# A graph layer, linear attention and a ternary FFN in one kernel: first weights in four parts, edge words later, one FFN step moved

## The chip, the cores and the metric

The kernel runs on one core of a Trainium2 chip. Its engines work side by side and wait for each other by semaphores: TensorE (PE; its weight loads are PEld), VectorE (DVE), ScalarE (ACT), GpSimd (POOL), and SyncE (SP), which here issues the DMAs. The metric is the device time of one execution in microseconds; lower is better.

## The reference

The inputs are 1250 nodes of 512 features, 20000 edges (source, target; sorted by target), and the weights. Cut to what is computed:

```python
xn = layernorm(x)
# graph layer
msg_sum = segment_sum(xn[src], dst, num_segments=1250)
neigh = msg_sum / maximum(deg, 1.0)[:, None]
h = xn @ W_self + neigh @ W_neigh + b
h = where(h >= 0, h, 0.01 * h)
gnn = h / maximum(sqrt(sum(h * h, axis=1)), 1e-12)
# linear attention, 8 heads of 64
q, k, v = split(xn @ w_qkv)
qf, kf = elu(q) + 1.0, elu(k) + 1.0
kv = einsum('bhnd,bhne->bhde', kf, v)
z = einsum('bhnd,bhd->bhn', qf, kf.sum(axis=2))
mix = (einsum('bhnd,bhde->bhne', qf, kv) / (z[..., None] + 1e-6)) @ w_proj + b_proj
x = x + gnn + mix
# FFN; a weight is rounded to -1, 0, 1 times the mean magnitude of its group of 128
gate, up = bitlinear(layernorm(x), w_gate), bitlinear(layernorm(x), w_up)
out = x + bitlinear(silu(gate) * up, w_down)
```

## The kernel before

The nodes lie in ten tiles of 128 (the last has 98 rows). There is no loop at run time but in the edge counting; every engine has its own list of instructions, written out by hand, and semaphores order them. Most products are made of parts: a matrix is kept as a high part (`..._h`, rounded by ScalarE) and a low part (`..._l`, the difference, from VectorE or GpSimd), and `product` (L1232) makes three matmuls per block of 128 rows, so twelve for 128x512 by 512x512.

Stages, in the order of TensorE's list:
- K and V (steps s = 0 to 12): transposes of the normed tile s (`xn`, by VectorE) into `xnT_h` and `xnT_l`; for tile s-2 the K product and the V product; ScalarE's exp and VectorE's `k_feature`; for tile s-3 the sum of K features by V (`kv_accumulate`, L1252). Six weight blocks of 512x512 (K_, V_, Q_, PROJ_, NEIGH_, SELF_) pass through two raw buffers `raw_w` and three pairs `w_h`, `w_l`. ScalarE's `w_high` (L566) and the low half of a block are one instruction of 128x2048 each. The low halves of K and V are VectorE's (L875 to L878), those of the other four GpSimd's (`w_low`, L498). VectorE takes the layer-norm statistics of the tiles in three groups of 2, 4 and 4 (`stats_of`, L832); ScalarE's `std` and VectorE's `one_over_std` close each.
- Query (s = 0 to 11) and projection (s = 12 to 21). `q_rows(s)` waits for the feature of s-2 (`q_feature`, L980: a `tensor_scalar` and one more on VectorE, after ScalarE's exp). `attend(i)` at s = i + 5, `divide(i)` (the two `rz` instructions and one more) and the transposes of y at s = i + 7, the projection and VectorE's `add_mix` (L1005, into `x_sb`) at s = i + 12. Meanwhile the edges are prepared: `windows_out` (L927) packs, for 40 windows of 32 targets, the first chunk and the number of rounds into words in SBUF; VectorE reads them into registers, two words in each of s = 2 to 11 (`load_word`, L362), TensorE one in each of s = 5 to 14 (`load_rounds`).
- Counting: VectorE makes one-hot tiles `lo_hot` and `key_hot` of a window's edges, its head two windows ahead and its tail in a loop of as many rounds as the words say; TensorE multiplies them (L1340). Windows 0, 1 and 2 follow the projections of tiles 4, 7 and 9. VectorE writes the tail of window 0 in s = 15.
- Neighbour, self and message products, the second norm, and the rounding of the FFN weights by ScalarE beside them.
- FFN. `STEPS` lists 36 steps (j, c): block j of 128 hidden features, chunk c of 512, 384 or 354 nodes. A full step (j < 11) has twelve groups of matmuls, for gate, up and, of block j-1, down (`SLOTS`); the last three, (11, c), only the four down ones. A group's PSUM bank is emptied by ScalarE (g0, u0, d0, d2) or VectorE; for d0 and d2 GpSimd adds ScalarE's copy to `accT`. GpSimd also makes gate times up (`hidden`, L542) and the low half of it (`hidden_low`, L535), which the down groups of the same chunk a block later need. A group waits for the one seven before it to be emptied. At the end SP sends `accT` to the output in twelve DMAs, for each chunk and each block of 128 features one (L473).

## Time and profile before

| | |
|---|---|
| median of 3 runs | 503.92 us (503.81 to 504.52) |
| the profiled execution | 503.6 us, of which the span is 501.8 us |
| busy, of the span: PE, PEld | 465.8 us (93%), 382.3 us (76%) |
| busy, of the span: DVE, ACT, POOL | 407.7 us (81%), 308.8 us (62%), 202.7 us (40%) |
| chain that ended last, by engine | PE 79%, DVE 8%, ACT 3%, issue 3%, POOL 3%, DVEq 2%, DMA 1% |
| its largest line | L1237, the matmuls of `product`, 29% |

A timeline row gives start and length in us; with "x2" the length is that of the whole group, and what stands in brackets is the engine's idle time before it and whose end is taken to have ended it. Lengths overlap a little, as an engine starts one instruction while the last one drains. "issue" is time in which an engine waited for nothing that the profile shows; register loads and branches fall under it. Spans on GpSimd are rough. The chain by engine says where the end is decided: nearly always by TensorE's own work, and else by the engine that it waits for at that moment. So a saving counts where TensorE stands still or behind its last matmul.

### The profile page before, as it was taken

What the parts mean: (1) busy time and instruction counts of PE and PEld (TensorE: products, weight loads), DVE (VectorE), ACT (ScalarE), POOL (GpSimd) and SP (SyncE); (2) the same over time, 40 slices, a digit from 0 to 9 for tenths busy, and PEclk for the clock granted to TensorE, in tenths of its full rate; (3) what the DMA queues carried; (4) which work ended last, traced back from release to release, by engine and by line L of the source; (5) the groups of instructions that cost most, each with busy time, mean ns of one, the idle gap of its engine ahead of it and who ended that gap; (6) DMA issues with size and microseconds to landing.
All of it is one profiled execution on the core that took longest, in us unless ns stands there. A gap on an engine that the chain in (4) does not pass through costs nothing.

```text
span 501.8 us, 9022 instructions
## 1 busy us (share of the span) xinstructions
PE 465.8 (93%) x2516; PEld 382.3 (76%) x2516; DVE 407.7 (81%) x951; ACT 308.8 (62%) x742; POOL 202.7 (40%) x176
## 2 busy tenths in 40 slices
PE   1998999699897999989999999999999999999993
PEld 1787888489773667757777777776999999999992
DVE  4849735766786599976888888869999999999993
ACT  5185665522343547876766667348787777788772
POOL 1009400700400000000233322313799999999996
PEclk9999999999997999999999999999999999999998
DMA  8954442200022313333232220301111111010005
GB/s 326 379 183 137 142 120 65 84 1 2 0 86 63 79 61 97 100 118 88 64 87 75 65 65 24 75 22 33 32 33 32 33 33 31 13 26 8 0 3 204
DMA packets 47047, 38.71 MB, mean 77 GB/s; under 512 B 19598, under 2 KB 36270, under 8 KB 46992
## 3 DMA queue, kind: packets, MB, share of 16 engines
q1 hardware_dynamic: 46992, 38.06, 25.1%
q8 instruction: 24, 0.39, 0.3%
q14 instruction: 31, 0.25, 0.1%
HBM read 26.84 MB, written 6.89 MB: 67 GB/s over the span
## 4 chain that ended last, share of the span: by engine, by line
PE 79%; DVE 8%; ACT 3%; issue 3%; POOL 3%; DVEq 2%; DMA 1%; POOLq 0%; SPq 0%; ACTq 0%
PE ps L1237 29%; PE ps L1497 18%; PE ps L1413 10%; PE ps L1513 8%; PE ps L1340 6%; PE ps L1417 2%; PE ps L1229 2%; DVE key_hot L1022 2%; DVE ex L984 2%; ACT w_h L570 1%; POOL accT L551 1%; PE ps L1252 1%; DMA raw_w<-in_L_mix_w_qkv 1%; PE ps L1328 1%; DVE ex L857 1%
## 5 line engine op out<-in xcount | busy, mean ns | idle before, releaser
L1497 PE MATMUL ps<-xnT_h,t_w 128*128 128x384 f32 (+2 forms) x264 | 94.1, 357 | 1.0 <-DVE gate_s L1174 0.9
L1497 PE MATMUL ps<-xnT_l,t_w 128*128 128x384 f32 (+2 forms) x264 | 92.7, 352 | 0.0
L551 POOL TENSOR_TENSOR accT<-down_s,accT 128x512 f32<-128x512 f32 (+2 forms) x66 | 71.5, 1087 | 10.1 <-ACT down_s L762 9.0
L527 POOL TENSOR_TENSOR kf<-kf,b_bc 128x512 f32<-128x512 f32 x8 | 10.6, 1320 | 152.5 <-ACT kf L703 152.5
L1237 PE MATMUL ps<-w_h,xnT_h 128*128 128x512 f32 (+1 forms) x160 | 66.9, 418 | 4.3 <-DVE w_l L877 4.1
L1022 DVE TENSOR_SCALAR key_hot<-iota,edge 125x320 f16<-125x320 f16 x244 | 69.7, 327 | 0.1
L1018 DVE TENSOR_TENSOR lo_hot<-iota,edge 125x256 f16<-125x256 f16 x122 | 53.5, 438 | 16.8 <-PE ps L1340 9.3
L1237 PE MATMUL ps<-w_l,xnT_h 128*128 128x512 f32 (+1 forms) x160 | 64.3, 402 | 0.0
L1174 DVE SCALAR_TENSOR_TENSOR gate_s<-ps,sc,gate_s 128x512 f32<-128x512 f32 (+2 forms) x99 | 63.7, 644 | 0.6
L1237 PE MATMUL ps<-w_h,xnT_l 128*128 128x512 f32 (+1 forms) x160 | 63.8, 399 | 0.0
L1174 DVE SCALAR_TENSOR_TENSOR up_s<-ps,sc,up_s 128x512 f32<-128x512 f32 (+2 forms) x99 | 63.6, 642 | 0.0
L661 ACT ACTIVATE raw_f<-raw_f,round_c,rinv 128x128 f32<-128x128 f32 x132 | 54.0, 481 | 2.9 <-DMA raw_f<-in_L_ffn_w_gate 1.6
L1497 PEld LDWEIGHTS ps<-xnT_h,t_w 128*128 128x128 f32 x264 | 49.7, 188 | 6.9 <-DVE gate_s L1174 1.2
L762 ACT ACTIVATE down_s<-ps,sc 128x512 f32<-128x512 f32 (+2 forms) x66 | 39.8, 607 | 20.7 <-PE ps L1513 17.1
L1497 PEld LDWEIGHTS ps<-xnT_l,t_w 128*128 128x128 f32 x264 | 49.8, 188 | 3.7
L1340 PE MATMUL ps<-key_hot,lo_hot 125*128 125x320 f16 x244 | 44.5, 308 | 8.0 <-DVE key_hot L1022 7.9
L1513 PE MATMUL ps<-hT_h,t_d 128*128 128x512 f32 (+2 forms) x132 | 46.7, 354 | 1.3 <-issue 1.3
L500 POOL TENSOR_TENSOR w_l<-raw_w,w_h 128x2048 fp32r<-128x2048 f32 x4 | 18.5, 4647 | 70.9 <-ACT w_h L570 70.9
L1513 PE MATMUL ps<-hT_l,t_d 128*128 128x512 f32 (+2 forms) x132 | 46.6, 353 | 0.0
L1174 DVE SCALAR_TENSOR_TENSOR accT<-ps,sc,accT 128x512 f32<-128x512 f32 (+2 forms) x66 | 42.2, 643 | 1.7 <-PE ps L1513 1.6
L542 POOL TENSOR_TENSOR up_s<-gate_s,up_s 128x512 f32<-128x512 f32 (+2 forms) x33 | 35.9, 1089 | 18.3 <-DVE up_s L1174 18.3
L1413 PE MATMUL ps<-pn_h,cnt_h 128*128 128x512 f32 (+1 forms) x100 | 41.6, 416 | 0.0
(163 smaller groups left out, 1021.9 us busy)
## 6 DMA issues: line engine op xcount, KB each, us to landing
raw_w<-in_L_mix_w_qkv SPq DMA_DIRECT2D x3, 1024.0 KB, 6.1
piece<-in_L_ffn_w_gate SPq DMA_DIRECT2D x11, 256.0 KB, 4.7
piece<-in_L_ffn_w_up SPq DMA_DIRECT2D x11, 256.0 KB, 4.3
piece<-in_L_ffn_w_down SPq DMA_DIRECT2D x11, 256.0 KB, 3.3
raw_f<-in_L_ffn_w_gate SPq DMA_DIRECT2D x11, 256.0 KB, 2.7
raw_f<-in_L_ffn_w_up SPq DMA_DIRECT2D x11, 256.0 KB, 2.9
...
```

Source lines behind the costliest of these rows:

```text
L542: pool.tensor_tensor(up_s[:, t % 3, 0:w], gate_s[:, t % 2, 0:w], up_s[:, t % 3, 0:w], ALU.mult).then_inc(hid_ready, 1)
L551: pool.tensor_tensor(acc_rows(t, slot), down_s[:, (add_turn(t, slot) - 1) % 3, 0:c1 - c0], acc_rows(t, slot), ALU.add).then_inc(added, 1)
L661: last = act.activation(raw_f[:, u % 3, c, :], raw_f[:, u % 3, c, :], ACT.Identity, bias=round_c[:, 0:1], scale=rinv[:, KC * u + c:KC * u ...
L762: act.activation(dest, group_rows(t, slot), ACT.Copy, scale=scale_of(t, slot)).then_inc(act_ev, 1)
L1018: dve.tensor_tensor(lo_hot[0:UK, m:m + PAIR, :], iota[0:UK, 0:P].unsqueeze(1).to_broadcast([UK, PAIR, P]), edge[0:UK, 0, bass.ds(c, PAIR)] ...
L1022: last = dve.tensor_scalar(key_hot[0:UK, m + n, :], iota[0:UK, :], float(w * KEYS), edge[0:UK, 1, bass.ds(c + n, 1)], ALU.add, ALU.is_equal)
L1174: dve.scalar_tensor_tensor(out=dest, in0=group_rows(t, slot), scalar=scale_of(t, slot), in1=dest, op0=ALU.mult, op1=ALU.add).then_inc(dve_ ...
L1237: last = pe.matmul(out_, lhs(ql), rhs(qr), start=(n == 0), stop=(n == 3 * len(pairs) - 1))
L1340: last = pe.matmul(ps[:, bank, 0:KEYS], lo_hot[0:UK, m + n, :], key_hot[0:UK, m + n, :], start=False, stop=False, skip_group_check=True)
L1413: pe.matmul(ps[0:ROWS[d], msg_bank(d), :], cnt[ql][d % CNT_PAIRS][0:ROWS[s], s, 0:ROWS[d]], pn[qr][0:ROWS[s], s, :], start=start, stop=Fal ...
L1497: last = pe.matmul(group_rows(t, slot), t_w[:, j % 3, n, part, :], xnT[q][:, n, c0:c1], start=(q == 0), stop=(q == 1))
L1513: last = pe.matmul(group_rows(t, slot), t_d[(j - 1) % 3][:, n, :], hT[q][(j - 1) % 3][:, c0:c1], start=(q == 0), stop=(q == 1))
```

## The change

1. K and V are loaded in four DMAs of 256 KB each (128 rows of the weight), each with its own semaphore. ScalarE rounds them in four instructions each. The low half of K is four instructions of VectorE, two of them ahead of the first `xnT_l`; the low half of V is four of GpSimd, ahead of all its other blocks. The K and V product of tile 0 waits for each part by itself. All other low halves on GpSimd are four instructions as well. The statistics groups are 2, 2 and 6 tiles, and the loads of x are cut to match.
2. `windows_out` stands in s = 6 instead of 1, VectorE's word loads in s = 7 to 16 instead of 2 to 11, TensorE's in s = 7 to 16 instead of 5 to 14, with the wait for `e_reg` there.
3. Steps (10, 2) and (11, 0) change places. In (11, 1) and (11, 2) VectorE empties all four groups; ScalarE and GpSimd do nothing there. The output goes out in six DMAs of two feature blocks each, the last one from ScalarE's queue.

```diff
-        X_LOADS = [(0, 2), (2, 6), (6, NT - 1), (NT - 1, NT)]
-        STAT_GROUPS = [(0, 2), (2, 6), (6, NT)]
+        X_LOADS = [(0, 2), (2, 4), (4, NT - 1), (NT - 1, NT)]
+        STAT_GROUPS = [(0, 2), (2, 4), (4, NT)]
...
+        STEPS[CH * FT - 1:CH * FT + 1] = [STEPS[CH * FT], STEPS[CH * FT - 1]]
...
+        ACT_SLOTS = [("g0", "u0", "d0", "d2") if j < FT else ("d0", "d2") if c == 0 else () for j, c in STEPS]
+        DVE_SLOTS = [[slot for slot in SLOTS[t] if slot not in ACT_SLOTS[t]] for t in range(len(STEPS))]
...
+        WORDS_AT = 6
...
+        def out_chunk(eng, c, n0, n1):
...
+            eng.dma_start(outT.rearrange("(n p) s -> p n s", p=P)[:, n0:n1, c0:c1], accT[:, n0:n1, c0:c1]
+                          ).then_inc(out_done, 16)
...
-            load_w(K_)
-            load_w(V_)
+            for blk in (K_, V_):
+                rows = W_BLOCKS[blk].rearrange("(k p) n -> p k n", p=P)
+                for k in range(KC):
+                    sp.dma_start(raw_w[:, blk, k], rows[:, k]).then_inc(first_in[blk][k], 16)
...
+            for c in range(CH):
+                out_chunk(sp, c, 0, KC // 2)
+                if c < CH - 1:
+                    out_chunk(sp, c, KC // 2, KC)
...
+            for k in range(KC):
+                pool.wait_ge(kv_high, KC + k + 1)
+                pool.tensor_tensor(w_of(V_, 1)[:, k, :], raw_w[:, V_, k], w_of(V_, 0)[:, k, :].bitcast(F32),
+                                   ALU.subtract).then_inc(v_low, 1)
...
             def w_low(blk):
-                pool.wait_ge(wh_ready, blk + 1)
-                pool.tensor_tensor(w_of(blk, 1)[:, :, :], raw_w[:, blk % 2], w_of(blk, 0)[:, :, :].bitcast(F32),
-                                   ALU.subtract).then_inc(w_ready, 1)
+                pool.wait_ge(wh_ready, blk - 1)
+                for k in range(KC):
+                    last = pool.tensor_tensor(w_of(blk, 1)[:, k, :], raw_w[:, blk % 2, k],
+                                              w_of(blk, 0)[:, k, :].bitcast(F32), ALU.subtract)
+                last.then_inc(w_ready, 1)
...
+            def first_high(blk):
+                for k in range(KC):
+                    act.wait_ge(first_in[blk][k], 16)
+                    act.activation(w_of(blk, 0)[:, k, :], raw_w[:, blk, k], ACT.Copy).then_inc(kv_high, 1)
...
+            for k in range(2):
+                k_low_of(k)
             low_T(0, th_ready, xnT, xnT_ready)
+            for k in range(2, KC):
+                k_low_of(k)
             low_T(1, th_ready, xnT, xnT_ready)
-            for blk in (K_, V_):
-                dve.wait_ge(wh_ready, blk + 1)
-                dve.tensor_tensor(w_of(blk, 1)[:, :, :], raw_w[:, blk], w_of(blk, 0)[:, :, :].bitcast(F32),
-                                  ALU.subtract).then_inc(wkv_ready, 1)
...
-                    if s == 1:
-                        windows_out()
...
-                    if 2 <= s:
-                        words.extend(load_word(dve, n) for n in range(2 * (s - 2), 2 * (s - 1)))
+                if s == WORDS_AT:
+                    windows_out()
+                if WORDS_AT < s <= WORDS_AT + NT:
+                    words.extend(load_word(dve, n) for n in range(2 * (s - WORDS_AT - 1), 2 * (s - WORDS_AT)))
...
+                    if parts is not None:
+                        pe.wait_ge(parts, k + 1)
...
-                    rounds.append(load_rounds(pe, s - ATT_LAG))
+                if s == WORDS_AT + 1:
+                    pe.wait_ge(e_reg, 1)
+                if WORDS_AT < s <= WORDS_AT + NT:
+                    rounds.append(load_rounds(pe, s - WORDS_AT - 1))
```

The first place is VectorE's list at the start, from its second `xn`; before:

```order
L851 TENSOR_SCALAR xn<-x_sb,mv,rstd 128x512
L865 TENSOR_TENSOR xnT_l<-ps,xnT_h 128x4x128 [waits th_ready] x2
L877 TENSOR_TENSOR w_l_54<-raw_w,w_h_53 128x2048 [waits wh_ready]
L877 TENSOR_TENSOR w_l_56<-raw_w,w_h_55 128x2048 [waits wh_ready]
L838 BN_STATS stats<-x_sb 128x6 [waits x_in1]
```

and now:

```order
L883 TENSOR_SCALAR xn<-x_sb,mv,rstd 128x512
L907 TENSOR_TENSOR w_l_54<-raw_w,w_h_53 128x512 [waits kv_high] x2
L897 TENSOR_TENSOR xnT_l<-ps,xnT_h 128x4x128 [waits th_ready]
L907 TENSOR_TENSOR w_l_54<-raw_w,w_h_53 128x512 [waits kv_high] x2
L897 TENSOR_TENSOR xnT_l<-ps,xnT_h 128x4x128 [waits th_ready]
L870 BN_STATS stats<-x_sb 128x6 [waits x_in1]
```

Each of VectorE's two large instructions was behind both `xnT_l`. Now half of K's stands ahead of the first, and V's is gone from this engine.

The second place is VectorE's list where step 12 ends and step 13 begins with `divide` of tile 8; before:

```order
L995 TENSOR_TENSOR xn<-ps,rz 128x512 [waits yt_done,dve_step]
L865 TENSOR_TENSOR yT_l<-ps,yT_h 128x4x128 [waits yh_ready]
L1005 TENSOR_TENSOR x_sb<-ps,x_sb 128x512 [waits mix_done,xb_ready]
L991 TENSOR_SCALAR rz<-ps 128x8 [waits att_done]
L992 RECIPROCAL rz<-rz 128x8 [waits dve_step]
```

and now (`wreg` holds the words):

```order
L1032 TENSOR_TENSOR xn<-ps,rz 128x512 [waits yt_done,dve_step]
L897 TENSOR_TENSOR yT_l<-ps,yT_h 128x4x128 [waits yh_ready]
L1042 TENSOR_TENSOR x_sb<-ps,x_sb 128x512 [waits mix_done,xb_ready]
L371 TENSOR_LOAD wreg
L371 ISA x2
L371 TENSOR_LOAD wreg
L371 ISA x2
L1028 TENSOR_SCALAR rz<-ps 128x8 [waits att_done]
L1029 RECIPROCAL rz<-rz 128x8 [waits dve_step]
```

Two register loads have come in between `x_sb` and `rz`; the same stands in steps 12 and 14 to 16.

The third place is GpSimd's list at the end, from the gate-up product of step (10, 1); before:

```order
L542 TENSOR_TENSOR up_s<-gate_s,up_s 128x384 [waits dve_ev,silu_ready]
L551 TENSOR_TENSOR accT<-down_s,accT 128x354 [waits added,act_ev]
L535 TENSOR_TENSOR hT_l_83<-up_s,hT_h_80 128x384 [waits hh_ready]
L551 TENSOR_TENSOR accT<-down_s,accT 128x354 [waits added,act_ev]
L542 TENSOR_TENSOR up_s<-gate_s,up_s 128x354 [waits dve_ev,silu_ready]
L551 TENSOR_TENSOR accT<-down_s,accT 128x512 [waits added,act_ev]
L535 TENSOR_TENSOR hT_l_83<-up_s,hT_h_80 128x354 [waits hh_ready]
L551 TENSOR_TENSOR accT<-down_s,accT 128x512 [waits added,act_ev]
L551 TENSOR_TENSOR accT<-down_s,accT 128x384 [waits added,act_ev] x2
L551 TENSOR_TENSOR accT<-down_s,accT 128x354 [waits added,act_ev] x2
```

and now:

```order
L565 TENSOR_TENSOR up_s<-gate_s,up_s 128x384 [waits dve_ev,silu_ready]
L574 TENSOR_TENSOR accT<-down_s,accT 128x512 [waits added,act_ev]
L558 TENSOR_TENSOR hT_l_83<-up_s,hT_h_80 128x384 [waits hh_ready]
L574 TENSOR_TENSOR accT<-down_s,accT 128x512 [waits added,act_ev]
L574 TENSOR_TENSOR accT<-down_s,accT 128x354 [waits added,act_ev] x2
L565 TENSOR_TENSOR up_s<-gate_s,up_s 128x354 [waits dve_ev,silu_ready]
L558 TENSOR_TENSOR hT_l_83<-up_s,hT_h_80 128x354 [waits hh_ready]
```

The two additions of 512 nodes (step (11, 0)) now stand ahead of the last product `up_s` and the last `hT_l`, and the four additions behind those are gone. TensorE's list moves in the same way: after (10, 1) the four groups of (11, 0), then the twelve of (10, 2), then (11, 1) and (11, 2).

## Rows read from the trace of the kernel before

**Rows 1.** Timeline, start: start us, length us, engine, line, tiles [idle <-releaser].

```profile
7.01 1.91 ACT L570 ACTIVATE w_h<-raw_w 128x2048 fp32r<-128x2048 f32 x1 [0.89 <-DMA raw_w<-in_L_mix_w_qkv]
...
9.44 1.29 DVE L865 TENSOR_TENSOR xnT_l<-ps,xnT_h 128x512 fp32r<-128x512 f32 x2 [2.09 <-ACT xnT_h L588]
10.64 4.48 DVE L877 TENSOR_TENSOR w_l<-raw_w,w_h 128x2048 fp32r<-128x2048 f32 x2
```

**Rows 2.** The chain that ended last, at the start: start us, us, what.

```profile
13.07 8.48 PE ps L1237 x24
21.99 5.55 PE ps L1237 x24
```

**Rows 3.** Timeline of VectorE and TensorE, last statistics to first K feature.

```profile
22.14 0.18 DVE L839 BATCH_NORM_AGGREGATE mv<-stats 128x2 f32<-128x6 f32 x1
...
22.93 0.18 DVE L839 BATCH_NORM_AGGREGATE mv<-stats 98x2 f32<-98x6 f32 x1
...
26.34 0.69 DVE L860 SCALAR_TENSOR_TENSOR kf<-ps,ex 128x512 f32<-128x512 f32 x1
...
27.81 1.06 PE L1252 MATMUL ps<-vx,kf 128*128 128x130 f32 x8
```

**Rows 4.** Timeline of VectorE, TensorE, GpSimd, then TensorE's waits of 88:160.

```profile
37.81 4.46 DVE L857 TENSOR_SCALAR ex<-ex 128x512 f32<-128x512 f32 x1 [1.14 <-ACT ex L596]
...
43.05 1.16 PE L1252 MATMUL ps<-vx,kf 128*128 128x130 f32 x8 [1.32 <-DVE kf L860]
...
89.76 9.31 POOL L500 TENSOR_TENSOR w_l<-raw_w,w_h 128x2048 fp32r<-128x2048 f32 x2 [2.34 <-ACT w_h L570]
...
91.99 2.64 DVE L984 TENSOR_SCALAR ex<-ex 128x512 f32<-128x512 f32 x1 [3.44 <-ACT ex L635]
...
95.27 4.08 DVE L984 TENSOR_SCALAR ex<-ex 128x512 f32<-128x512 f32 x1
...
PE ps L1237 <- DVE qfT L985: 4.3, 2, 2.6
```

**Rows 5.** Timeline of VectorE and TensorE in the query and projection stages.

```profile
111.10 0.17 DVE L991 TENSOR_SCALAR rz<-ps 128x8 f32<-128x8 f32 x1 [0.56 <-issue]
...
122.00 0.17 DVE L991 TENSOR_SCALAR rz<-ps 128x8 f32<-128x8 f32 x1 [0.87 <-issue]
...
129.70 1.13 PE L1328 MATMUL ps<-kvb,qfT 128*128 128x130 f32 x8 [1.62 <-DVE xn L995]
...
138.23 0.69 DVE L1005 TENSOR_TENSOR x_sb<-ps,x_sb 128x512 f32<-128x512 f32 x1 [1.01 <-PE ps L1237]
...
145.56 0.69 DVE L1005 TENSOR_TENSOR x_sb<-ps,x_sb 128x512 f32<-128x512 f32 x1 [0.77 <-PE ps L1237]
...
150.69 0.45 PE L1340 MATMUL ps<-key_hot,lo_hot 125*128 125x320 f16 x2 [0.89 <-DVE key_hot L1022]
```

**Rows 6.** By stretch: PE, PEld, DVE, ACT, POOL busy; PEclk, DMA share, GB/s.

```profile
160.00:162.00 2.00, 2.00 (x6) 1.52 (x6) 0.00 (x0) 2.00 (x6) 0.00 (x0) 0.50 0.36 91
164.00:166.00 2.00, 2.00 (x10) 1.62 (x9) 0.13 (x1) 2.00 (x5) 0.00 (x0) 1.00 0.33 108
```

**Rows 7.** Timeline of GpSimd, VectorE and the SP queue at the end.

```profile
484.01 1.29 POOL L535 TENSOR_TENSOR hT_l<-up_s,hT_h 128x512 fp32r<-128x512 f32 x1
...
486.24 1.01 POOL L542 TENSOR_TENSOR up_s<-gate_s,up_s 128x384 f32<-128x384 f32 x1
...
488.49 0.57 DVE L1174 SCALAR_TENSOR_TENSOR accT<-ps,sc,accT 128x354 f32<-128x354 f32 x1
...
493.06 4.98 POOL L551 TENSOR_TENSOR accT<-down_s,accT 128x512 f32<-128x512 f32 x5
...
492.25 6.92 SPq L473 DMA_DIRECT2D out<-accT  x12
```

**Rows 8.** The same view by stretch, of the last microseconds.

```profile
498.00:499.00 1.00, 0.00 (x0) 0.00 (x0) 0.00 (x0) 0.00 (x0) 0.04 (x1) 0.50 1.02 367
500.50:501.00 0.50, 0.00 (x0) 0.00 (x0) 0.00 (x0) 0.00 (x0) 0.00 (x0) 0.50 0.42 136
```

More of the change, by code:

```diff
@@ L174, in gnn_mix_ffn_kernel @@
         raw_in = [sem(f"raw_in{s}") for s in range(2)]
+        first_in = [[sem(f"first_in{blk}_{k}") for k in range(KC)] for blk in range(2)]
         bias_in = sem("bias_in")
@@ L185, in gnn_mix_ffn_kernel @@
         wh_ready = sem("wh_ready")
-        wkv_ready = sem("wkv_ready")
+        kv_high, k_low, v_low = sem("kv_high"), sem("k_low"), sem("v_low")
         w_ready = sem("w_ready")
@@ L298, in act_turn, with is_full, full_of @@
         def act_turn(t, slot):
[L300 to L302 removed]
+            return turn_in(ACT_SLOTS, t, slot) + 1
         def dve_turn(t, slot):
[L306 to L308 removed]
+            return turn_in(DVE_SLOTS, t, slot) + 1
         def add_turn(t, slot):
[L312 removed]
+            return turn_in(ADD_SLOTS, t, slot) + 1
         def slot_of(n):
[L316 to L319 removed]
+            t = 0
+            while n >= len(SLOTS[t]):
+                n -= len(SLOTS[t])
+                t += 1
+            return t, SLOTS[t][n]
+        def is_full(t):
+            return 0 <= t < len(STEPS) and STEPS[t][0] < FT
+        def full_of(t):
+            return sum(j < FT for j, c in STEPS[:t])
         def group_rows(t, slot):
@@ L421, in _ @@
                 if blk < 4:
-                    sp.wait_ge(wkv_ready, blk - 1)
+                    sp.wait_ge((k_low, v_low)[blk - 2], KC)
                 else:
@@ L1230, in transposes, with product @@
                 return last
-            def product(out_, pairs):
+            def product(out_, pairs, parts=None):
                 n = 0
-                for lhs, rhs in pairs:
+                for k, (lhs, rhs) in enumerate(pairs):
+                    if parts is not None:
+                        pe.wait_ge(parts, k + 1)
                     for ql, qr in PASSES:
@@ L1239, in product, with node_rows @@
                 return last
-            def node_rows(i, blk, bank, left=xnT):
+            def node_rows(i, blk, bank, left=xnT, parts=None):
                 return product(ps[0:ROWS[i], bank, :],
                                [(lambda q, k=k: left[q][:, k, cols(i)], lambda q, k=k: w_of(blk, q)[:, k, :])
-                                for k in range(KC)])
+                                for k in range(KC)], parts)
             def kv_accumulate(i):
@@ L1286, in _ @@
                     pe.wait_ge(xnT_ready, i + 1)
-                    if i == 0:
-                        pe.wait_ge(wkv_ready, 1)
                     if i >= 2:
                         pe.wait_ge(kf_ready, i - 1)
-                    node_rows(i, K_, K_BANK + i % 2).then_inc(k_done, 1)
-                    if i == 0:
-                        pe.wait_ge(wkv_ready, 2)
+                    node_rows(i, K_, K_BANK + i % 2, parts=k_low if i == 0 else None).then_inc(k_done, 1)
                     if i >= 2:
                         pe.wait_ge(v_ready, i - 1)
-                    last = node_rows(i, V_, V_BANK + i % 2)
+                    last = node_rows(i, V_, V_BANK + i % 2, parts=v_low if i == 0 else None)
                     last.then_inc(v_done, 1)
@@ L1323, in attend @@
                     pe.wait_ge(kvb_ready, 2)
-                    pe.wait_ge(e_reg, 1)
                 if i >= 2:
```

117 lines of the change are left out of this document (59 added, 58 removed).

## The prediction

> **What bounds the kernel now.** I read the page first: TensorE has work for all but 36 us of the span (the table above), so what can be won lies in those and in what follows its last matmul. Then the timeline of each engine at the places where TensorE stands. Four of them lie where the change works. (a) At the start the first K product starts at 13.07, released by VectorE's low half of K, the first of the two `w_l` of 10.64 [rows 1, 2]. (b) Two `tensor_scalar` of VectorE in the query stage take 2.64 and 4.08 us, and end when the first and the second of GpSimd's two 128x2048 subtractions (9.31 us together) end; one of 4.46 us stands at 37.81 beside the subtraction for Q [rows 4]. Alone such an instruction takes about 0.4. TensorE waits 1.3 us for the first and 4.3 us for the other two. (c) In the query stage VectorE stands still for 0.56 to 0.87 us before `rz`, where it loads two edge words, though what `rz` waits for is long done; TensorE waits for VectorE at 129.70 and, at the first count window, at 150.69 [rows 5]. (d) At the end GpSimd ends its five additions at 498.04, the twelve output DMAs go out one after another, and bytes flow until about 500.7 [rows 7, 8].
>
> Sums are made against the profiled execution: 503.6 us, of which 501.8 are the span. The median before is 503.92, so I add 0.3 at the end.
>
> **Start: K and V in four parts.** The bytes come no sooner: K lands at 6.99 either way. New is what follows. ScalarE rounds part k as it lands. One 2048-wide `w_h` takes 1.91 us, with 0.89 idle before it [rows 1], so four 512-wide ones take about 0.5 each: 6.15 to 8.15, instead of 7.01 to 8.92. Its first `xnT_h` copy can so start at 8.15. VectorE has a free stretch of 2.09 us before `xnT_l` at 9.44 [rows 1]. The first two `k_low` pieces go in there: a quarter of 2.24 us is 0.56, plus some 0.06 of start, so until 8.5. `xnT_l` 0 is then computed from 8.75 to 9.44, and TensorE starts at about 9.55: 13.07 - 9.55 = 3.5 us earlier. Pieces 2 and 3 are ready at 10.0 and 10.5, and TensorE needs the third after six matmuls, over 2 us after its start (24 take 8.48 at first [rows 2]). V's low halves are now GpSimd's: its 128x512 subtraction costs 1.29 [rows 7], so from about 10.4 in four steps to 15.6 (16.1 if VectorE takes the port in between). TensorE wants the last V part after its 21st matmul, near 17.0: covered, with 0.9 us to spare. The first 24 matmuls take 8.48 us where 24 later ones take 5.55 [rows 2]; I keep the 8.48 for the new start too.
>
> What is late next is VectorE's and ScalarE's chain to the first K feature. Statistics now come in groups of two and six tiles, at 0.8 us a tile (22.14 to 22.93 [rows 3]). Two tiles: 11.35 (when that part of x lands behind K and V) to 12.95. Two `xn`, stalled by GpSimd's V pieces, until 15 to 16.4. Six tiles: until 20 to 21.2. From the last statistic to the first K feature it took 27.03 - 23.11 = 3.9 us [rows 3]: ready between 23.9 and 25.1. TensorE asks for it at 27.81 - 3.5 = 24.3. So of the 3.5 us between 2.8 and 3.5 are kept. Taken: **-3.0** (bounds -1.0, should the six-tile group run 2 us later still, and -4.0, should the fast matmuls come earlier).
>
> Here the Trainium skill speaks against the edit twice. "SBUF — State Buffer", section "Who interferes with whom", says that a VectorE instruction with two SBUF inputs and a GpSimd one that reads SBUF lock each other out for the whole instruction. In the trace of before no two-input VectorE instruction stands beside a GpSimd one at the start; by that rule `k_low` 3 and the first `v_low` would hold each other up for up to 0.6 us, within the slack above. The same page's summary wants one DMA rather than several where the transfer is the bound; the twelve output DMAs of 177 to 256 KB move 367 GB/s [rows 8], so the row bears no cost for parts of 256 KB. By the page K would be later, and that is the third rival below.
>
> **GpSimd's subtractions in four pieces.** A VectorE instruction that meets one now waits for a quarter: at most 1.3 instead of 4.6. The price on GpSimd is 4 x 1.29 - 4.65 = 0.5 us a block; nobody waits for these blocks (PROJ is wanted by TensorE's first projection, some 35 us after it is done). The stall at 37.81 shrinks from 4.46 to about 1.2, so the feature is done near 39.7, and TensorE wants it at 41.7: the whole wait of 1.3 us before 43.05 goes, **-1.3** (-0.9 to -1.4). In the query stage `ex` 0 is wanted at 91.99; the piece then running ends by 92.3, the feature by 93.3, and TensorE, free at 92.8, loses 0.6 instead of 2.6. `ex` 1 gets through by 94.9, before TensorE's next product at 96.2. So the 4.3 us of the waits [rows 4] become 0.6: **-3.7** (-2.4 if VectorE loses the port twice in a row; at most -3.9).
>
> **Edge words later.** `windows_out` (1.2 us) leaves step 1, where TensorE was waiting for the port stall anyway, for step 6, where VectorE no longer loads words and stood idle as well: nothing. The ten pairs of word loads move from steps 2 to 11 to steps 7 to 16. TensorE's own load and its wait for `e_reg` come after `attend`, one step after `windows_out`: nothing. Steps 2 to 6 had VectorE idle, so nothing is won there. In steps 12 to 15 four pairs now stand ahead of the tail of window 0. A pair costs 0.65 to 0.95 (the idle of 0.56 to 0.87, and the overlap of about 0.08 that it breaks) [rows 5]: 2.6 to 3.8 us. Of this, idles of 1.01 and 0.77 us before `x_sb` take up 1.8. The rest, 0.8 to 2.0, comes out as TensorE's wait for `key_hot` at 150.69, which grows from 0.89. I take the upper rows, since five of the seven gaps before `rz` are like that at 122.00: **+1.85** (bounds -0.8, see the rivals, and +3.6, if TensorE, idle for longer, spends another stretch at half clock; its granted clock is 0.50, the lower level of 1.2 GHz, in 160 to 162, after the waits of window 0 [rows 6]).
>
> **The end.** Step (11,0) now stands ahead of (10,2). It needs `hT_l` of (10,0), which ends at 485.30 [rows 7]; TensorE would reach it some 0.8 earlier and waits. GpSimd's queue decides: the product of 384 at 486.24 (1.01), then `accT` 512 (1.29), `hT_l` 384 (1.01), `accT` 512 (1.29) and two `accT` 354 (under 1.01 each) bring it to the last product at about 492.6; `up_s` to 493.5, ScalarE 0.5, `hT_l` to 495.0. TensorE's last four groups start at 495.1; before, GpSimd's `hT_l` for them was done by 493.1. But they are now emptied by VectorE alone, from 495.8 in steps of 0.5 (0.57 for one, overlapping) to 497.9; GpSimd's last addition ended at 498.04. Half of the last chunk was sent a microsecond ahead, the other half goes out on ScalarE's queue (354 KB, 0.95 us at 367 GB/s [rows 8]), with nothing of the first chunk still queued in front of it. With some 1.3 us from the last result to the first byte: last byte near 500.2, where it was 500.7. **-0.4** (bounds -1.3, and +0.9 if ScalarE's queue is slower to start or GpSimd gets later).
>
> Sum: -3.0 - 1.3 - 3.7 + 1.85 - 0.4 = -6.55. Profiled time 503.6 - 6.55 = 497.05; on the scale of the median, **497.3**.
>
> **Rivals.** First, *the start is swallowed*: VectorE's six-tile statistics, behind GpSimd's V pieces, make `xnT_l` 2 or the first feature later than TensorE needs by 2 us more. For it: the chain above is just in time. Against: 0.8 us a tile is firm. The start gives 1.0: 499.3. Second, *the port goes back to GpSimd*: if pieces queued back to back win it again, the query stage gives 1.7, not 3.7, and the stall at 37.81 0.3: 500.3. For it: both queues hold the next instruction ready, and no row shows who is served first. Against: VectorE's 2.64 ended with the first subtraction, though the second was ready behind it [rows 4]. Third, *the parts do not come apart*: each part pays for itself and K's last lands over 2 us later, or all land at 6.99 together; then the start gives 0.5 to 2.4, near 499.0. Fourth, *the words are cheap*: the pairs in steps 5 and 6 cost 0.57 (111.10), those in 7 to 11 0.87 (122.00); if that is so because they are the sixth to tenth, the wait of 1.62 before `attend` 7 [rows 5] goes as well, and the words give 0.8 instead of costing 1.85: 494.7. Fifth, *slower*: TensorE's longer idle at window 0 leaves it at the lower clock level not to 162 but through windows 1 and 2. Each 12-matmul product costs at most its full-clock length of 2.8 (half of 5.55) again there, and five stand in that stretch: up to +14 on 497.3. The sign turns when about two and a half products are slow (6.55 / 2.8); with four it ends at 508.5. Against it: the granted clock was back at 1.00 in 164 to 166 [rows 6], with VectorE as busy as before.
>
> **Chances.** Forecast 0.60; start swallowed 0.11; port 0.10; parts 0.05; words cheap 0.08; slower 0.03; and 0.03 that small losses add up to within 0.2% (503.9). The forecast's own terms span about 495 to 499.5. For 8 in 10, I take 494.3 to 500.4, leaving out the slower case, the null and the edges. 0.2%, 1.0 us, is about what a measurement of this kernel can tell from no change: faster 0.94, same 0.03, slower 0.03.
>
> **What would show it.** Start: first product of TensorE at 9.3 to 9.8; the first K feature matmul at 24 to 25. Pieces: no VectorE `tensor_scalar` over 1.7 us up to 100 us; TensorE's waits for `qfT` together under 1.5. Words: the wait for `key_hot` at window 0 about 2.7 instead of 0.89, with gaps of 0.6 to 0.9 on VectorE between `x_sb` and `rz`. End: TensorE's last four groups about 1.9 later with respect to the FFN's beginning, and the last byte not later. The forecast is wrong if TensorE stands a second time before 25 us, if window 0 costs more than 3 us, or if a wait of the counting loop grows because weights or ternary blocks arrive by their own clock and not by TensorE's.

## The result and the profile after

| | before | changed |
|---|---|---|
| median | 503.99 us (503.81 to 504.52, 4 runs) | 495.51 us (494.67 to 496.21, 4 runs) |
| ratio | | 0.9833, 95% interval 0.9818 to 0.9849 |
| the profiled execution, its span | 503.6, 501.8 us | 495.9, 494.1 us |

The forecast was 497.3 with a range of 494.3 to 500.4. The profiled execution is 7.7 us shorter, where the sum of the forecast's steps was 6.55. The medians here are 8.5 us apart; the same two kernels measured twice more, below, are 6.9 (e5) and 5.6 us (e12) apart, so this is the largest of three.

To see where, I take five marks from TensorE's timeline that stand in the same order in both kernels: the first key accumulation, the last one, the first `attend`, the first counting matmul, and the second pair of down matmuls of step (10,0). The lengths between them are the stages:

| us | to first key sum | key stage | to first `attend` | to first count | to (10,0) | to the end |
|---|---|---|---|---|---|---|
| before | 27.81 | 56.94 | 23.80 | 40.00 | 329.96 | 23.29 |
| changed | 24.76 | 56.79 | 19.79 | 40.06 | 330.34 | 22.36 |
| difference | -3.05 | -0.15 | -4.01 | +0.06 | +0.38 | -0.93 |

Their sum is -7.70, the difference of the two spans.

Timeline of the changed kernel at the start (start us, length us, engine, line, tiles, [idle <-releaser]); it answers to [rows 1 and 3]:

```profile
7.26 1.29 DVE L907 TENSOR_TENSOR w_l<-raw_w,w_h 128x512 fp32r<-128x512 f32 x2
...
9.54 0.80 PE L1283 MATMUL ps<-w_h,xnT_h 128*128 128x512 f32 x1 [0.56 <-DVE xnT_l L897]
10.21 5.50 POOL L516 TENSOR_TENSOR w_l<-raw_w,w_h 128x512 fp32r<-128x512 f32 x4 [7.89 <-ACT w_h L607]
...
24.76 1.16 PE L1298 MATMUL ps<-vx,kf 128*128 128x130 f32 x8 [0.26 <-DVE kf L892]
```

TensorE starts at 9.54 instead of 13.07, and waits 0.26 for the first key feature, for which it did not wait before.

Timeline of VectorE and GpSimd beside the port, key stage and query stage, which answers to [rows 4], and the line of TensorE's waits for 0 to 160:

```profile
34.87 1.14 DVE L889 TENSOR_SCALAR ex<-ex 128x512 f32<-128x512 f32 x1 [1.14 <-ACT ex L624]
...
43.85 1.32 DVE L924 TENSOR_SCALAR edge_p<-edge_i 80x250 int32<-80x250 int32 x1
...
53.60 1.16 PE L1298 MATMUL ps<-vx,kf 128*128 128x130 f32 x8 [1.06 <-DVE kf L892]
...
86.55 10.59 POOL L522 TENSOR_TENSOR w_l<-raw_w,w_h 128x512 fp32r<-128x512 f32 x8 [2.34 <-ACT w_h L593]
...
88.79 0.60 DVE L1021 TENSOR_SCALAR ex<-ex 128x512 f32<-128x512 f32 x1 [3.44 <-ACT ex L663]
...
93.87 0.86 DVE L1021 TENSOR_SCALAR ex<-ex 128x512 f32<-128x512 f32 x1 [2.35 <-ACT ex L663]
```

```profile
PE ps L1298 <- DVE kf L892: 1.3, 2, 1.1
PE ps L1283 <- DVE qfT L1022: 0.6, 1, 0.6
```

The 4.46, 2.64 and 4.08 are now 1.14, 0.60 and at most 0.86, and the waits for `qfT` 0.6 instead of 4.3. But the wait of 1.32 for `kf` has a successor of 1.1. The row of 43.85 is the first of five such operations on the edge list, 1.27 to 1.38 each.

VectorE and TensorE around the word loads, which answers to [rows 5]:

```profile
114.78 0.17 DVE L1028 TENSOR_SCALAR rz<-ps 128x8 f32<-128x8 f32 x1 [0.87 <-issue]
...
122.54 1.13 PE L1369 MATMUL ps<-kvb,qfT 128*128 128x130 f32 x8 [1.62 <-DVE xn L1032]
...
126.17 0.17 DVE L1028 TENSOR_SCALAR rz<-ps 128x8 f32<-128x8 f32 x1
...
128.41 0.16 DVE L1028 TENSOR_SCALAR rz<-ps 128x8 f32<-128x8 f32 x1
...
143.54 0.44 PE L1381 MATMUL ps<-key_hot,lo_hot 125*128 125x320 f16 x2 [0.89 <-DVE key_hot L1059]
```

In steps 7 to 11 the gaps are as before, and so is the wait of 1.62. In steps 12 to 16, where the forecast had four pairs at 0.65 to 0.95, the `rz` rows have no gap, and the first wait for `key_hot` is 0.89 as before, not 2.7.

GpSimd, VectorE and the queues at the end, which answers to [rows 7]; and the last microseconds by stretch [rows 8]:

```profile
487.33 0.93 POOL L558 TENSOR_TENSOR hT_l<-up_s,hT_h 128x354 fp32r<-128x354 f32 x1 [0.61 <-ACT hT_h L814]
...
489.03 2.06 DVE L1211 SCALAR_TENSOR_TENSOR accT<-ps,sc,accT 128x354 f32<-128x354 f32 x4 [0.79 <-PE ps L1557]
...
491.18 0.42 ACTq L399 DMA_DIRECT2D out<-accT  x1
```

```profile
492.50:493.00 0.50, 0.00 (x0) 0.00 (x0) 0.00 (x0) 0.00 (x0) 0.00 (x0) 0.50 0.97 368
493.00:493.50 0.50, 0.00 (x0) 0.00 (x0) 0.00 (x0) 0.00 (x0) 0.00 (x0) 0.50 0.33 116
```

### The profile page after: what moved, and what is told of

Same layout as the page of the kernel before. It is cut to its first block, busy times and chain, and to the rows that moved or that the text cites. A ratio compares the mean times of both kernels' runs of the same rounds, so it can differ in the third digit from the quotient of the medians.

```text
span 494.1 us, 9044 instructions
## 1 busy us (share of the span) xinstructions
PE 467.3 (95%) x2516; PEld 382.5 (77%) x2516; DVE 402.7 (81%) x957; ACT 307.5 (62%) x744; POOL 206.8 (42%) x188
## 4 chain that ended last, share of the span: by engine, by line
PE 80%; DVE 10%; issue 3%; ACT 2%; DVEq 2%; DMA 1%; SPq 1%
PE ps L1283 26%; PE ps L1541 20%; PE ps L1557 10%; PE ps L1457 10%; PE ps L1381 6%; PE ps L1461 2%; DVE key_hot L1059 2%; PE ps L1273 2%; DMA x_sb<-in_x 1%; PE ps L1298 1%; DVE stats L870 1%; PE ps L1369 1%; PE ps L1553 1%; DVE xn L883 1%; ACT w_h L593 1%
## 5 line engine op out<-in xcount | busy, mean ns | idle before, releaser
L574 POOL TENSOR_TENSOR accT<-down_s,accT 128x512 f32<-128x512 f32 (+2 forms) x62 | 68.0, 1098 | 10.0 <-ACT down_s L790 9.0
L1381 PE MATMUL ps<-key_hot,lo_hot 125*128 125x320 f16 x244 | 45.7, 314 | 7.3 <-DVE key_hot L1059 7.0
L790 ACT ACTIVATE down_s<-ps,sc 128x512 f32<-128x512 f32 (+2 forms) x62 | 37.8, 609 | 20.4 <-PE ps L1557 18.5
L1211 DVE SCALAR_TENSOR_TENSOR accT<-ps,sc,accT 128x384 f32<-128x384 f32 (+2 forms) x70 | 44.2, 640 | 1.5 <-PE ps L1557 1.5
L522 POOL TENSOR_TENSOR w_l<-raw_w,w_h 128x512 fp32r<-128x512 f32 x16 | 20.8, 1336 | 49.4 <-ACT w_h L593 49.4
```

Of the source, the lines that this page charges most:

```text
L574: pool.tensor_tensor(acc_rows(t, slot), down_s[:, (add_turn(t, slot) - 1) % 3, 0:c1 - c0], acc_rows(t, slot), ALU.add).then_inc(added, 1)
L790: act.activation(dest, group_rows(t, slot), ACT.Copy, scale=scale_of(t, slot)).then_inc(act_ev, 1)
L1211: dve.scalar_tensor_tensor(out=dest, in0=group_rows(t, slot), scalar=scale_of(t, slot), in1=dest, op0=ALU.mult, op1=ALU.add).then_inc(dve_ ...
L1381: last = pe.matmul(ps[:, bank, 0:KEYS], lo_hot[0:UK, m + n, :], key_hot[0:UK, m + n, :], start=False, stop=False, skip_group_check=True)
```

## The experiments

The medians of the kernel before lie between 501.8 and 504.0 in the four comparisons, and its single runs within one of them 3 us apart. So medians settle effects of 2 or 3 us here, and the lengths of the stages settle the smaller ones: from the first key sum to the first count, stages of the same code agree within 0.12 us in all traces, but for one that the clock made longer (e1 and e6, below). The first column does not: ten traces with the new start have 24.71 to 26.36, four with the old one 27.08 to 27.81. All of them, each from one profiled execution:

| run | to first key sum | key stage | to `attend` | to first count |
|---|---|---|---|---|
| e1, words early | 25.00 | 56.80 | 23.88 | 40.01 |
| e2, loads behind | 26.36 | 56.79 | 19.83 | 38.12 |
| e3, edges in step 8 | 25.50 | 55.45 | 19.80 | 40.06 |
| e4, both | 26.33 | 55.47 | 19.79 | 38.13 |
| e5, changed again | 24.83 | 56.80 | 19.80 | 40.05 |
| e6, before with pieces | 27.08 | 56.80 | 22.34 | 40.03 |
| e7, before with words moved | 27.15 | 56.97 | 23.78 | 39.95 |
| e8, changed, halves whole | 24.89 | 57.06 | 23.77 | 40.03 |
| e9, start undone | 27.28 | 56.83 | 19.80 | 40.02 |
| e10, end undone | 25.06 | 56.82 | 19.80 | 40.06 |
| e11, both again | 24.94 | 55.45 | 19.79 | 38.12 |
| e12, changed, third time | 24.71 | 56.78 | 19.80 | 40.06 |

**e1: the edge words where they were.**

```diff
-        WORDS_AT = 6
+        WORDS_AT = 1
-                if s == WORDS_AT:
-                    windows_out()
+                    if s == WORDS_AT:
+                        windows_out()
...
-                if s == WORDS_AT + 1:
-                    pe.wait_ge(e_reg, 1)
-                if WORDS_AT < s <= WORDS_AT + NT:
-                    rounds.append(load_rounds(pe, s - WORDS_AT - 1))
+                if ATT_LAG <= s < NT + ATT_LAG:
+                    if s == ATT_LAG:
+                        pe.wait_ge(e_reg, 1)
+                    rounds.append(load_rounds(pe, s - ATT_LAG))
```

> The changed kernel with windows_out back in step 1 and the word loads back in steps 2 to 11, all else as changed. The step on record (a pair of word loads costs 0.65 to 0.95 us of VectorE wherever it stands, and in steps 12 to 15 this ends as TensorE's wait at window 0) expects this kernel 1.85 us faster than the changed one, about 493.7. The theory formed from the two traces (a pair of loads takes about 1.26 us from the dispatch of the instruction ahead of it, as at 109.84 to 111.10 before, and shows only where less work than that stands queued ahead; in steps 12 to 16 enough stands ahead, so it costs nothing there) expects no change, 495.2 to 495.9, gaps of about 0.87 ahead of rz in steps 7 to 11 as before, and none in 12 to 16 in either. That the edit wins time (loads in steps 2 to 4 hold up the query features for which TensorE waits) would make this kernel 0.5 to 1.5 slower, with TensorE's waits for qfT over 0.6.

Measured: 500.1 us (498.54 to 501.22), ratio to before 0.9943 (0.9925 to 0.9961). That is 4 to 5 slower than the changed kernel, which none of the three had. Timeline of VectorE and TensorE in the query stage of this run:

```profile
91.69 0.22 DVE L966 COPY wrow<-ps 1x80 f32<-1x80 f32 x1
91.94 0.37 DVE L969 SCALAR_TENSOR_TENSOR wpack<-wrow 1x10 f32<-1x10 f32 x2
92.24 1.29 DVE L971 SCALAR_TENSOR_TENSOR wflo<-wrow 1x40 int32<-1x40 f32 x1
93.56 1.18 DVE L973 SCALAR_TENSOR_TENSOR wreg<-wpack 1x10 int32<-1x10 f32 x1
94.67 1.34 DVE L977 TENSOR_SCALAR wreg<-wflo 1x10 int32<-1x10 int32 x2
96.05 1.28 DVE L980 TENSOR_TENSOR wreg<-wreg,wflo 1x10 int32<-1x10 int32 x2
97.26 0.41 DVE L1021 TENSOR_SCALAR ex<-ex 128x512 f32<-128x512 f32 x1
...
98.45 0.50 PE L1283 MATMUL ps<-xnT_h,w_h 128*128 128x512 f32 x1 [2.23 <-DVE qfT L1022]
```

`windows_out` takes 5.6 us instead of 1.2. Behind the copy it has eight operations of 10 to 40 elements on one partition, of 0.15 to 0.18 each in step 6 of the changed kernel. Here four of the eight last 1.18 to 1.29, as long as a piece of GpSimd's (the two of L977 and the two of L980 are one short and one long each): each of the four ends when the piece that is running ends. So VectorE gets the port after every piece, but only for one or two instructions; then the next piece has it. The feature that TensorE wants stands behind all of them. That the pairs of loads cost nothing in steps 12 to 16 does show: to the first count it is 40.01 here and 40.06 in the changed kernel.

**e2: VectorE's loads at another place in the same step.**

```diff
-                if WORDS_AT < s <= WORDS_AT + NT:
-                    words.extend(load_word(dve, n) for n in range(2 * (s - WORDS_AT - 1), 2 * (s - WORDS_AT)))
                 if ATT_LAG <= s < NT + ATT_LAG:
                     divide(s - ATT_LAG)
                 if YT_LAG <= s < NT + YT_LAG:
                     low_T(s - YT_LAG, yh_ready, yT, yl_ready)
+                if WORDS_AT < s <= WORDS_AT + NT:
+                    words.extend(load_word(dve, n) for n in range(2 * (s - WORDS_AT - 1), 2 * (s - WORDS_AT)))
```

> The changed kernel with VectorE's pair of word loads moved from ahead of rz to behind the low half of the attention output in the same step. If a pair shows only where little work is queued ahead of it, the five gaps of 0.86 to 0.91 in steps 7 to 11 shrink to under 0.3 each, VectorE's backlog of 5 x 0.87 = 4.3 goes, and with it TensorE's wait of 1.6 before the attention of the seventh tile: 1.6 faster than the changed kernel, 493.9. If a pair costs its 0.87 wherever it stands, the gaps only move, the wait stays: no change, 495.5. If it now stands ahead of something more urgent (the next query copy), 0 to 1 slower.

Measured: 494.9 us (492.11 to 496.38), ratio to before 0.9832 (0.98 to 0.9864). The stage to the first count is 38.12 instead of 40.06: 1.9 shorter. VectorE and TensorE there:

```profile
112.22 0.15 DVE L1028 TENSOR_SCALAR rz<-ps 128x8 f32<-128x8 f32 x1
...
114.25 0.28 DVE L1021 TENSOR_SCALAR ex<-ex 128x226 f32<-128x226 f32 x1 [0.31 <-issue]
114.87 0.16 DVE L1028 TENSOR_SCALAR rz<-ps 128x8 f32<-128x8 f32 x1
...
122.34 1.06 PE L1369 MATMUL ps<-kvb,qfT 128*128 128x130 f32 x8
```

The gaps of 0.87 are gone and the wait of 1.6 with them; at the new place 0.31 is left in the step shown and nothing in the next one. The entries of VectorE's queue say why. In the changed kernel a pair of loads holds the queue from 113.53 to 114.73, right behind the start of the instruction ahead of it (113.52), and the engine has 0.39 us of work left: `rz` starts at 114.78. In e2 the pair begins with `xn` at 112.66, and `low_T`, 0.68 us more of work, stands ready behind `xn`. In steps 12 to 16 of the changed kernel it is the same: the pair of 124.93 to 126.12 runs beside `xn` and `yT_l`, and `rz` follows at 126.17 without a gap. So a pair takes some 1.2 us of the queue, and shows only where less work than that is left to the engine. One line of the changed kernel's trace, the loads alone:

```profile
L371 DVEq TENSOR_LOAD <-wreg x20: 298/303/552, 110.0 to 152.2; - x20
```

The median hardly shows the gain (494.9 beside 495.5), and this kernel's start was 1.6 later in its trace; see e11.

**e3 and e4: the operations on the edge list out of GpSimd's way; and both edits together.**

```diff
-                if s == 5:
+                if s == 8:
                     edge_parts()
```

> The changed kernel with edge_parts (five small additions of VectorE) in step 8 of the key stage and not in step 5. In the changed kernel's trace they take 1.27 to 1.32 us each beside GpSimd's five bias additions (39.60 to 46.3 and later), and TensorE waits 1.06 for the key feature at 53.60. If sharing the port makes them long, they take 0.2 to 0.5 each in step 8 and the wait of 1.06 goes: 1.0 faster than the changed kernel, 494.5. If they are long by themselves, the wait only comes later: no change, 495.5.

> The edits of the two kernels before this one together: word loads behind the low half of the attention output, and edge_parts in step 8. If both theories hold and the two waits lie apart in time, the gains add: 1.6 + 1.0 = 2.6 faster than the changed kernel, 492.9. If only one holds, 493.9 or 494.5; if neither, 495.5.

Measured: e3 495.73 us (493.11 to 496.59), ratio 0.9854 (0.9827 to 0.9882); e4 492.83 us (492.58 to 494.95), ratio 0.9806 (0.978 to 0.9831). The same two operations in e3 are

```profile
63.08 0.28 DVE L924 TENSOR_SCALAR edge_p<-edge_i 80x250 int32<-80x250 int32 x1
63.28 0.28 DVE L925 TENSOR_SCALAR edge_p<-edge_i 80x250 int32<-80x250 int32 x1
```

0.28 each instead of 1.3, and the key stage is 55.45 instead of 56.80: 1.35 shorter. It was the same alternation, with GpSimd's additions of 128x512: there all five waited. The median of e3 does not show the gain (495.7, where the changed kernel has 495.5 to 496.6). So the 1.3 us of the wait at 43.05 [rows 4] could be had, but only after these five were moved.

**e5 to e8: pieces and words, each alone.** e5 is the changed kernel again. e6 and e7 make one of the two edits in the kernel before; e8 takes the pieces out of the changed one (the reverse of the first diff; V's low half stays in four).

```diff
-                pool.tensor_tensor(w_of(blk, 1)[:, :, :], raw_w[:, blk % 2], w_of(blk, 0)[:, :, :].bitcast(F32),
-                                   ALU.subtract).then_inc(w_ready, 1)
+                for k in range(KC):
+                    last = pool.tensor_tensor(w_of(blk, 1)[:, k, :], raw_w[:, blk % 2, k],
+                                              w_of(blk, 0)[:, k, :].bitcast(F32), ALU.subtract)
+                last.then_inc(w_ready, 1)
```

and for e7, with TensorE's loads moved in the same way:

```diff
-                    if s == 1:
+                if s == 6:
                     windows_out()
-                    if 2 <= s:
-                        words.extend(load_word(dve, n) for n in range(2 * (s - 2), 2 * (s - 1)))
+                if 7 <= s <= 6 + NT:
+                    words.extend(load_word(dve, n) for n in range(2 * (s - 7), 2 * (s - 6)))
```

> The changed kernel itself, as the reference for the three beside it on this chip. Ratio to the kernel before 0.983, as it was first measured; from the first key accumulation to the first attention as in its first trace (24.76 to 101.34: 76.6 us).

> The kernel before with one edit: GpSimd's low halves in four pieces of 128x512. The edge words stay in step 1. The step on record (the pieces alone take the query stage's waits from 4.3 to 0.6 and the wait at 43.05 away) expects 5.0 faster than before, ratio 0.990. The theory formed from the word loads' run (VectorE gets in only after each GpSimd piece, one instruction at a time, so the small operations of windows_out in step 1 take 1.2 to 1.3 us each instead of 0.2, 5.5 us in all instead of 1.2) expects TensorE's wait for the second query feature to stay over 2 and the edit alone to be worth 0 to 0.8 us: ratio 0.998 to 1.000.

> The kernel before with one edit: windows_out in step 6, word loads in steps 7 to 16. GpSimd's low halves stay whole. The step on record expects 1.85 slower than before, ratio 1.004. The theory that the move only pays together with the pieces expects no change (ratio 0.999 to 1.001), since in step 1 windows_out runs at 100.0 behind both long subtractions, with GpSimd done, in 1.2 us, beside TensorE's product; were the move worth something by itself, up to 1.2 faster, 0.9975.

> The changed kernel with one edit undone: GpSimd's low halves of the four later blocks whole, 128x2048, again (V's stay in four pieces). The step on record expects the query stage's waits back at 4.3 and the one of 1.3 in the key stage back: 5.0 slower than the changed kernel. The theory from the two traces: the query stage back, 3.7 to 4.0 slower, and in the key stage only 0.3, since the wait of 1.3 at 43.05 had been replaced by one of 1.1 at 53.60, which now goes again: 4.0 to 4.3 slower, ratio to before 0.9915. The clock may add or take 1.

| | median us | ratio to before, 95% interval | to `attend` |
|---|---|---|---|
| e5, changed | 496.58 | 0.985 (0.9813 to 0.9887) | 19.80 |
| e6, pieces alone | 503.95 | 1.0011 (0.9991 to 1.0031) | 22.34 |
| e7, words alone | 502.85 | 0.9999 (0.9978 to 1.0021) | 23.78 |
| e8, changed without pieces | 499.59 | 0.9933 (0.9907 to 0.9959) | 23.77 |

Each edit alone is worth nothing that the medians show, and the two together take 4.0 us from the stage (between the medians of e5 and e8 it is 3.0). By the stage the words alone give 0.02 and the pieces alone 1.46: in e6 TensorE waits 0.56 and 2.18 us for `qfT`, before it was 2.60 and 1.68. In e6 the rows of e1 stand again, and the one long wait is still there; in e8 it is the whole block that VectorE waits for:

```profile
94.34 1.29 DVE L936 SCALAR_TENSOR_TENSOR wflo<-wrow 1x40 int32<-1x40 f32 x1
95.67 1.18 DVE L938 SCALAR_TENSOR_TENSOR wreg<-wpack 1x10 int32<-1x10 f32 x1
...
100.55 0.50 PE L1239 MATMUL ps<-xnT_h,w_h 128*128 128x512 f32 x1 [2.18 <-DVE qfT L987]
```

```profile
92.47 4.05 DVE L1019 TENSOR_SCALAR ex<-ex 128x512 f32<-128x512 f32 x1
```

e6 and e1 have the same work in this stage and 22.34 and 23.88 us: in e1 the granted clock fell to 0.50, the level of 1.2 GHz, in 100 to 102, behind the wait, and in e6 it did not. That e6's median is nevertheless no better than before's stays open; seven of its ten runs take 503.4 to 504.8, five of them at a mean granted clock of 0.978, and the profiled one (501.9, 0.981) is not among these.

**e9 and e10: start undone, end undone.** e9 takes part 1 of the change back but for GpSimd's pieces of the four later blocks; e10 takes all of the end back.

```diff
-                for k in range(KC):
-                    sp.dma_start(raw_w[:, blk, k], rows[:, k]).then_inc(first_in[blk][k], 16)
+                sp.dma_start(raw_w[:, blk], W_BLOCKS[blk].rearrange("(k p) n -> p k n", p=P)).then_inc(first_in[blk][0], 16)
...
-        STAT_GROUPS = [(0, 2), (2, 4), (4, NT)]
+        STAT_GROUPS = [(0, 2), (2, 6), (6, NT)]
```

```diff
-        STEPS[CH * FT - 1:CH * FT + 1] = [STEPS[CH * FT], STEPS[CH * FT - 1]]
-        ACT_SLOTS = [("g0", "u0", "d0", "d2") if j < FT else ("d0", "d2") if c == 0 else () for j, c in STEPS]
+        ACT_SLOTS = [("g0", "u0", "d0", "d2") if j < FT else ("d0", "d2") for j, c in STEPS]
...
-                out_chunk(sp, c, 0, KC // 2)
-                if c < CH - 1:
-                    out_chunk(sp, c, KC // 2, KC)
+                for n in range(KC):
+                    out_chunk(sp, c, n, n + 1)
...
-            out_chunk(act, CH - 1, KC // 2, KC)
```

> The changed kernel with the start as before: K and V loaded and rounded whole, both low halves by VectorE after the first two tiles' low parts, x tiles and statistics in the groups of before. The step on record expects the first key product at 13.07 instead of 9.55, the first key accumulation near 27.8 instead of 24.8, and 3.0 us slower in all: 498.5 where the changed kernel has 495.5. The rival that the start is swallowed (VectorE late with what comes next, whenever TensorE starts) expects 1.0 or less, 496.5.

> The changed kernel with the end as before: steps (10,2) and (11,0) in the old order, ScalarE scaling d0 and d2 of both last steps with GpSimd adding them, and twelve output DMAs of 177 to 256 KB on SyncE's queue. The step on record took 0.4 us for the end (bounds -1.3 and +0.9); the two traces, from the last count on, show 0.9. So 0.9 slower than the changed kernel, 496.4, from the trace's reading; 495.9 from the step on record; if bandwidth alone sets the end (the same bytes either way), no change.

> Word loads behind the low half of the attention output and edge_parts in step 8, as in the fourth run, now beside the changed kernel on one chip. In the first traces the key stage was 1.3 shorter (24.76 to 81.55 against 26.33 to 81.80) and the stretch from the first attention to the first count 1.9 (101.34 to 141.40 against 101.59 to 139.72), the start 1.5 longer in that one trace. If the start was chance: 3.2 faster than the changed kernel, ratio to it 0.9935. If the start is longer because of the edits: 1.7 faster, 0.9965.

> The changed kernel, as the reference for the three beside it on this chip: ratio to the kernel before 0.983 to 0.985.

| | median us (range) | ratio to before, 95% interval | mean granted clock of the runs |
|---|---|---|---|
| e9, start undone | 496.81 (496.55 to 496.96) | 0.9886 (0.9864 to 0.9907) | 0.989, all five |
| e10, end undone | 496.92 (494.94 to 497.41) | 0.988 (0.9856 to 0.9905) | 0.981 to 0.989 |
| e11, both again | 492.63 (490.99 to 494.8) | 0.9801 (0.9773 to 0.9828) | 0.982 to 0.989 |
| e12, changed | 496.23 (494.52 to 497.17) | 0.9866 (0.9841 to 0.9891) | 0.982 to 0.990 |

e9: its first key accumulation is 2.57 later than e12's, and its first count 2.6 later (143.93 against 141.35), so the start is worth 2.6 in these two traces. But its last matmul ends 0.1 us earlier (starts at 490.43, e12's at 490.55). What lies between is the clock: granted at 0.50 from 150.1 to 156.9 in e9, but from 146.8 to 157.1 and again from 218.5 to 221.9 in e12. The windows by stretch (us; PE, PEld, DVE, ACT, POOL busy; PEclk, DMA share, GB/s), e9 first, then e12:

```profile
150.00:152.00 2.00, 1.46 (x5) 0.30 (x6) 1.84 (x7) 0.00 (x0) 0.00 (x0) 0.53 0.00 0
...
216.00:220.00 4.00, 1.70 (x13) 0.78 (x13) 2.79 (x9) 3.48 (x8) 0.00 (x0) 1.00 0.52 157
```

```profile
148.00:150.00 2.00, 1.56 (x6) 0.27 (x4) 1.74 (x7) 0.00 (x0) 0.00 (x0) 0.50 0.00 0
...
216.00:220.00 4.00, 2.28 (x12) 1.35 (x13) 3.41 (x13) 3.20 (x9) 0.00 (x0) 0.81 0.44 137
220.00:224.00 4.00, 4.00 (x17) 2.92 (x17) 3.72 (x15) 2.03 (x6) 0.00 (x0) 0.76 0.47 118
```

In both TensorE stands still for part of the time at window 0 and again from 216 on (busy 1.70 and 2.28 of 4 us), and at window 0 runs at the lower level behind it; in e12 this begins earlier, and near 216 it comes a second time. The two runs of e12 at 0.990 took 494.5 and 494.6, 2.0 less than e9's five; its runs at 0.982 and 0.983 took 496.7 to 497.2. The start's 2.6 us reach the end in some executions, and in others 2 of them are given back; between the medians of e9 and e12 0.6 is left. That is in the range that the rival of a swallowed start expected for e9, but not for its reason: the 2.6 us are still there at the first count.

e10: from the mark in (10,0) to the end it takes 23.33 us (471.67 to 495.0), e12 22.38 and the first trace of the changed kernel 22.36. The end is worth 0.95, and the medians differ by 0.7, with overlapping intervals. The rows of e10 are those of before: GpSimd's five additions last (to 491.19), and bytes at 382 and 333 GB/s in the last four microseconds in which data move:

```profile
486.23 4.96 POOL L572 TENSOR_TENSOR accT<-down_s,accT 128x512 f32<-128x512 f32 x5
```

```profile
490.00:492.00 2.00, 0.00 (x0) 0.00 (x0) 0.00 (x0) 0.00 (x0) 1.19 (x2) 0.50 1.05 382
492.00:494.00 2.00, 0.00 (x0) 0.00 (x0) 0.00 (x0) 0.00 (x0) 0.00 (x0) 0.50 0.95 333
```

e11: 3.6 faster than the changed kernel beside it (492.63 against 496.23), with the first key accumulation at 24.94, so the late start of e4 was not the edits' doing. This version beats both kernels; its two trials gave 0.9806 and 0.9801 of before.

## Why the prediction was right, and where it was wrong

**Start, -3.0.** The mechanism is right, and the size, but 3.05 is a lucky pair of traces; e9 against e12 has 2.57. TensorE's first product at 9.54 was forecast at 9.55, the first key accumulation lies in the forecast's 24 to 25, and K in parts came no later. What the edit moves is the first key feature: it ends at 24.70 instead of 27.03, 2.3 earlier. The other 0.7 comes from the trace of before, where TensorE itself was late: its first 24 matmuls took 8.48 [rows 2], 0.43 us apart until 18.75; in e6, with the same start, they took 7.70, 0.43 apart only until 17.04, then 0.23:

```profile
13.06 7.70 PE ps L1239 x24
```

There, in e7 and in e9 the first key accumulation began at 27.08 to 27.28, right behind the feature. With the new start TensorE comes to the feature too early and waits, 0.26 in the first trace and 0.41 to 1.62 in the nine others. That is a second stand before 25 us, which the prediction had named as a sign that it is wrong; yet it costs no more than the forecast's own sum, which had the feature between 23.9 and 25.1. In e2, e4 and, less, in e3 the parts of K did come later: ScalarE stood idle for 1.22 us in e2 and 0.81 in e4 before the second part of K landed, and the first product came at 10.98, 10.80 and 10.10. So the third rival holds in three of ten traces, at 0.7 to 1.5 us. And the hold-up of `k_low` 3 and the first piece of V, priced at up to 0.6, was 1.1 in e2 (VectorE's subtraction took 1.78 us instead of 0.68).

**Pieces in the key stage, -1.3.** Wrong: the wait at 43.05 went, but one of 1.06 at 53.60 came, and the stage gained 0.15. What is late next was not looked at behind the stall: five small operations on the edge list stand in VectorE's list beside GpSimd's additions and share the port one for one. e3 gives the missing 1.35.

**Query stage, -3.7.** The sum is right (-4.01) by luck, its reason is not. I gave it to the pieces alone and called the leaving of `windows_out` from step 1 "nothing". e6, e7, e8 and e1 show that it takes both: with whole blocks TensorE waits for the port anyway (e7: 0.02 gained); with pieces and `windows_out` left in step 1 it takes 5.6 us, and 1.46 is gained in e6 and nothing in e1, where the clock fell behind the wait. I had asked what one `tensor_scalar` waits for, and not how many instructions of VectorE lie in the stretch in which GpSimd has its eight pieces. The second rival (the port goes back to GpSimd) had the question right; no instruction waited for more than one piece.

**Edge words, +1.85.** This is the failed step of the sum: the cost is 0.06. A pair of loads shows as a gap only where less than some 1.2 us of work is left to the engine; I took the gap from [rows 5] as a cost of the pair and carried it to steps in which VectorE has its list full. The fourth rival had the time nearly right (494.7) by another mechanism, and its other half, that the wait of 1.62 before `attend` 7 goes as well, did not come, since steps 7 to 11 have their gaps as before. e2 takes that wait away by moving the loads within the step.

**End, -0.4.** The mechanism was right. At the mark in (10,0) the changed kernel is 6.77 ahead; with that taken off, the forecast's last four groups stand at 488.33 and VectorE's start on them at 489.03, and the rows say 488.36 and 489.03. The size was 0.93, inside the bounds. The last byte, forecast at 493.4 by the same shift, came near 493.2, with 116 GB/s on average in 493 to 493.5, and the span ends 0.9 behind it, where before it was 1.1.

**Clock.** The forecast's main case had no term for it. The fifth rival, slower, did not come, but the low stretch around window 0 is about 10 us long (145.2 to 155.4) instead of 6.8 (155.5 to 162.3), and the stage from the first count to (10,0) 0.38 longer. All fourteen traces have the two together. With the granted clock at 0.50 for 6.8 us of this stage it takes 328.4 to 328.7 (e3, e7, e8, e9); with 10.2 us 329.9 to 330.1 (before, e2, e10); with 13.6 us 330.3 to 331.4 (the other seven). Why the same kernel has the one stretch or the other stays open.

Together, forecast less measured: start +0.05, key stage -1.15, query stage +0.3, words +1.8, clock -0.4, end +0.5: 1.15 us more gained than the 6.55. That the total fits so well is in part luck: the key stage and the words were wrong by 1.15 and 1.8 to opposite sides, and the start came out at its forecast because the trace of before had a slow one.
